# Six tiles' LayerNorm moments on ScalarE, one stack's fixed rows copied by GpSimd, and the first batch's clipping moved ahead

## The chip, the cores and the metric

The kernel runs on one core of a Trainium2 chip (trn2). Times are device microseconds of one execution. Of the kernel before, two timed executions are known, 198.06 and 200.39 us (median 199.23), and one profiled execution of 198.09 us.

## The reference

For each of 8 batches of 256 tokens with 256 features:

```
xn  = (x - mean(x)) / sqrt(var(x) + 1e-5)              # LayerNorm without weights
q, k, v = split(xn @ Wqkv + bqkv)                      # 16 heads of 16
scores[k, q] = (k . q) / 4, and -10000 added where k comes after q
attn = softmax over q of each k's row; out[q] = sum over k of attn[k, q] * v[k]
ffn = fp8_round(clip(xn / s, -448, 448)) * s @ (w8 * w_scale).T
y   = x + out @ Wo + bo + ffn
```

What the change touches: the mean and the variance of each token, the masking and offset terms that the score product carries, and the fp8 rounding of `xn` (scaled, clipped, and rounded by adding and subtracting a big number made from its exponent).

## The kernel before

Tokens lie on the 128 partitions; a batch is two tiles, so `x_all` holds 16 tiles of 128x256. The attention runs through three stages per batch. **First**, `xn` is transposed (`xT`), projected to q and k, and each of q and k is split into three bf16 parts (part 0 on ScalarE, the rest and parts 1 and 2 on VectorE or GpSimd in `split`). DMAs of SyncE scatter the parts into a "stack": 96 rows of products (6 blocks of 16), and under them 32 rows from row 96 on (`ROW_MAX`), which hold fixed numbers (ones, powers of two for the causal mask) and, for q, three rows for the row maximum. There are 3 stacks, used in turn by batches; `fixed_in_stack(i)` copies the 32 fixed rows into stack i, `to_stack(b)` the 12 blocks of batch b. **Second** (`phase1`), one matmul per head and part of the square gives masked scores, VectorE takes the row maxima (`maxima(b, i)`, six per batch, each a reduction of 1024 elements from PSUM), negates and splits them (`negate_and_split`: four small instructions after maxima 2 and again after maxima 5), TensorE transposes them, ScalarE copies them (`max_out`), and a DMA of SyncE writes them into the q stack (`max_to_stack`). **Third** (`phase2`), the same product again with the maximum subtracted, ScalarE's exponentials, GpSimd's zeroing of the upper triangle (`causal`), and the product with v.

The order of work on each engine is written out by hand: a prologue, and then `all_steps` calls `run(st)` for steps n = -1 (`FIRST`) to 8. Step n does phase 2 of batch n, phase 1 of batch n+1, and the projections and splits of batch n+2. So the prologue prepares q and k of batches 0 and 1, the first step does phase 1 of batch 0 alone, and step 0 begins with phase 1 of batch 1 and phase 2 of batch 0. Engines work in order and are tied by semaphores (`wait_ge`); VectorE's and GpSimd's helper `link` makes an engine wait for its own last instruction.

In the prologue VectorE takes each tile's moments with `bn_stats` and joins them with `bn_aggr` (`moments`, `variances`), in three groups of tiles: batch 0, batch 1, and the 12 tiles of batches 2 to 7. `std` comes from ScalarE (`square_roots`), and `inverse_std` finishes it, for the last group at the end of the first step, just ahead of `normalise(2, 0)`. The fp8 path is `clip_x` (two passes over 512 elements), `magnitude_x` (two more) on VectorE and `round_x` (four instructions) on GpSimd. For batch 0 the clipping stands at the end of VectorE's prologue and the magnitude in the first step, between maxima 1 and 2. GpSimd's prologue ends with `split(1)` for q and k, `round_x(0, 0)` and `residual(0)`.

SyncE issues every DMA, in order: the inputs; then `fixed_in_stack(0)`, `to_stack(0)`, `fixed_in_stack(1)`, `to_stack(1)`, `fixed_in_stack(2)`; then in the steps the row maxima (`max_to_stack`), the outputs and the later batches' blocks. PE's `phase1(b, 0)` waits for the stack's DMAs (`stack_full`).

Of the kernel before, what the change touches and what calls it, by code (L numbers as in the profile page):

```python
# [27 lines left out]
ALU = mybir.AluOpType  # L28
# [9 lines left out]
P = 128  # L38
B = 8
# [13 lines left out]
PARTS = 3  # L53

# [86 lines left out]
def build(nc, x, wqkv, bqkv, wo, bo, w8, w8_scale, in_scale, out):  # L141
    ctx = ExitStack()
    with ctx:
        def sb(name, shape, dt=F32):
            return ctx.enter_context(nc.sbuf_tensor(name, shape, dt))
# [4 lines left out]
        def sem(name):  # L150
            return ctx.enter_context(nc.semaphore(name))
# [36 lines left out]
        mean_var = sb("mean_var", [P, NT, 2])  # L188
        var_eps = sb("var_eps", [P, NT])
# [52 lines left out]
        floor_ready = sem("floor_ready")  # L242

# [50 lines left out]
        def stack_full(b):  # L294

            turns = b // STACKS
            return 16 * (FIXED_DMAS + BLOCK_DMAS * (turns + 1) + turns)
# [28 lines left out]
        def _(sp):  # L326
# [4 lines left out]
            def fixed_in_stack(i):  # L331

                for dst, rows in ((k_stack, fixed_k), (q_stack, fixed_q)):
                    sp.dma_start(dst[ROW_MAX:ROW_MAX + FIXED_ROWS, i],
                                 rows[:].rearrange("r t p -> r (t p)").unsqueeze(1).to_broadcast([FIXED_ROWS, H, S])
                                 ).then_inc(stack_landed[i], 16)
# [72 lines left out]
            fixed_in_stack(1)  # L409
# [11 lines left out]
        def _(pool):  # L421
# [102 lines left out]
            round_x(0, 0)  # L524
            pool.wait_ge(out_bias_ready, 1)
# [7 lines left out]
        def _(act):  # L533
# [43 lines left out]
            def max_out(b, par, half, bk):  # L577

                c = 2 * b + half
                act.wait_ge(neg_step, NEG * c + NEG)  # L580
                wait(act, masked_ready, 2 * (b - 1))
                act.activation(e_sb[:, par, :, HALF * half:HALF * half + HALF], e_arg[:, half], ACT.Exp,
                               scale=SCALE).then_inc(e_ready, 1)
                act.wait_ge(max_mm, c + 1)
                wait(act, max_landed[half], 16 * b)
                src = bank[bk].ap() if bk else ps1[:]
                act.activation(max_rows[:, half, :], src.bitcast(BF16)[0:PARTS * HALF, 0:S],
                               ACT.Copy).then_inc(max_rows_ready, 1)

# [29 lines left out]
            def run(st):  # L619
# [30 lines left out]
                if st.has(1):  # L650
                    max_out(n + 1, 1 - p, 0, "B")
# [27 lines left out]
            square_roots(2)  # L679
# [4 lines left out]
        def _(dve):  # L684
            steps = [0]

            def link(ins, s=dve_chain):

                steps[0] += 1
                ins.then_inc(s, 1)  # L690
                dve.wait_ge(s, steps[0])
# [5 lines left out]

            def variances(g):
                lo, hi = X_GROUPS[g]
                for t in range(lo, hi):  # L700
                    ins = dve.bn_aggr(mean_var[:, t, :], stats[:, t, :])
                link(ins)
                dve.tensor_scalar(var_eps[:, lo:hi], mean_var[:, lo:hi, 1], EPS, None, ALU.add).then_inc(init_dve, 1)
# [156 lines left out]
            def run(st):  # L860
# [14 lines left out]
                if st.like == FIRST:  # L875
                    dve.wait_ge(w8_mm, 1)
                    dve.tensor_copy(w8T[:], pso[:, 0, 1].bitcast(BF16).rearrange("p (k o) -> p k o", k=KT)).then_inc(w8T_ready, 1)
                    magnitude_x(0, 0)
# [63 lines left out]
            at, last = X_GROUPS[2]  # L942
# [5 lines left out]
            moments(at, at + 5)  # L948
            rest1(1, 1, "q", "B")
            moments(at + 5, at + 8)  # L950
            rest1(1, 1, "k", "A")
            fp8_weight()
            dve.wait_ge(bias_mm, 1)
            dve.tensor_copy(bv_T[:], pso[:, 0, 0].rearrange("p (k m) -> p k m", k=KT)).then_inc(bv_T_ready, 1)
            link(moments(at + 8, last))
            variances(2)
# [6 lines left out]
            clip_x(0, 0)  # L963
# [4 lines left out]
        def _(pe):  # L968
# [15 lines left out]
            def phase1(st, b, par, i):  # L984
# [9 lines left out]
                if i == 0:  # L994
                    pe.wait_ge(stack_landed[b % STACKS], stack_full(b))
                if j == 0:
# [333 lines left out]
```

## Time and profile before

| | |
|---|---|
| median of the timed executions | 199.23 us (198.06 and 200.39) |
| the profiled execution's own time | 198.09 us |
| its span in the trace | 196.1 us (2.0 us lie around it) |
| TensorE matmul busy | 175.0 us, 89% |
| VectorE, GpSimd, ScalarE busy | 163.1, 122.8, 98.9 us |
| TensorE's share of the chain that ended last | 69% |
| DMA traffic | 20.35 MB |

The span counts from the first instruction of the trace to the last, the times in the rows further down from the same start. A busy share is an average: the first 58 us, in which the pipeline fills, and the rest have different limits. In a timeline row, "x2" joins two instructions, and the bracket says how long the engine sat idle before and what ended that. An instruction's length there includes time that it was held after it had been started.

### The profile page before, as it was taken

The page shows a single profiled execution, that of the slowest core. Times are in us where ns is not written, and L with a number is a line of the kernel's source. Part 1 is how long each engine was busy: PE and PEld are TensorE (multiplying, and loading weights), DVE is VectorE, ACT ScalarE, POOL GpSimd, SP SyncE. Part 2 cuts the span into 40 slices and gives each one's busy share as a digit, 9 for nine tenths or more (in the row PEclk, how much of TensorE's full clock was granted, in tenths as well). Part 3 has the DMA queues.
Part 4 walks back from the last instruction along what each step waited for, and adds up shares of the span by engine and source line. Part 5 has one row for each costly group of instructions (what it writes and reads, how often), then busy time and mean ns, then how long its engine had stood idle before and what let it go on. Part 6 is the DMA issues. An engine that isn't in the chain of part 4 may idle for free.

```text
span 196.1 us, 4708 instructions
## 1 busy us (share of the span) xinstructions
PE 175.0 (89%) x1677; PEld 137.2 (70%) x1677; DVE 163.1 (83%) x348; ACT 98.9 (50%) x171; POOL 122.8 (63%) x245
## 2 busy tenths in 40 slices
PE   4597648399989999999999999999999998989994
PEld 4476446278667878787878786878787877667572
DVE  2899989977989899889988998899889988981543
ACT  2624230146547744764466455655465645736921
POOL 7730704414996599459944995399629974873810
PEclk9979966669999999999999999999999999999999
DMA  5699999702540362127212641164106410001003
GB/s 166 177 330 213 219 209 227 140 0 62 156 112 3 89 187 59 55 68 190 78 57 61 162 112 58 38 179 120 53 23 175 137 57 3 3 3 56 3 3 107
DMA packets 23689, 20.35 MB, mean 104 GB/s; under 512 B 2563, under 2 KB 23411, under 8 KB 23667
## 3 DMA queue, kind: packets, MB, share of 16 engines
q1 hardware_dynamic: 23667, 20.06, 40.3%
q8 instruction: 14, 0.23, 0.5%
q14 instruction: 8, 0.07, 0.1%
HBM read 3.48 MB, written 2.10 MB: 28 GB/s over the span
## 4 chain that ended last, share of the span: by engine, by line
PE 69%; DVE 8%; DMA 8%; SPq 4%; issue 3%; POOL 3%; ACT 2%; DVEq 0%; ACTq 0%
PE bankB L1077 8%; PE pso L1052 7%; PE ps L1027 7%; PE bankA L1144 6%; PE bankA L1077 5%; DMA k_stack<-k_parts 4%; PE bankB L1085 4%; SPq L367 4%; PE ps L1004 3%; PE ps L1006 3%; PE pso L1058 3%; PE ps L999 3%; PE ps L1032 3%; DVE row_max L770 3%; DMA q_stack<-max_rows 2%
## 5 line engine op out<-in xcount | busy, mean ns | idle before, releaser
L474 POOL TENSOR_SCALAR_AFFINE_SELECT probs<-probs 128x256 f32<-128x256 f32 x128 | 54.7, 458 | 41.2 <-ACT probs L544 41.0
L770 DVE TENSOR_REDUCE row_max<-ps 128x4 f32<-128x1024 f32 (+1 forms) x48 | 58.2, 1216 | 10.4 <-PE ps L1006 9.8
L544 ACT ACTIVATE probs<-ps 128x1024 f32<-128x1024 f32 x48 | 49.0, 1024 | 30.4 <-PE ps L1027 24.3
L1004 PE MATMUL ps<-k_stack,q_stack 96*128 96x128 bf16 x128 | 19.5, 229 | 2.0 <-DVE row_max L770 2.0
L1027 PE MATMUL ps<-q_stack,k_stack 99*128 99x256 bf16 x128 | 20.0, 282 | 0.5 <-DMA q_stack<-max_rows 0.5
L1006 PE MATMUL ps<-k_stack,q_stack 125*128 125x128 bf16 x128 | 19.4, 228 | 0.0
L1077 PE MATMUL bankB<-xT,wqk_sb 128*128 128x256 f32 x64 | 17.3, 418 | 1.4 <-ACT xT L594 1.4
L1052 PE MATMUL pso<-probs,v_sb 128*32 128x256 f32 x256 | 17.3, 385 | 0.0
L999 PE MATMUL ps<-k_stack,q_stack 125*128 125x128 bf16 x128 | 11.1, 236 | 5.8 <-DMA k_stack<-k_parts 3.8
L1085 PE MATMUL bankB<-wqkv_sb,xT 128*128 128x256 f32 x64 | 15.3, 381 | 0.6 <-DVE q_rest L795 0.6
L484 POOL TENSOR_TENSOR x_sum<-x_clip,x_big 128x256 f32<-128x256 f32 x16 | 11.3, 725 | 7.1 <-DVE x_big L759 7.1
L1077 PE MATMUL bankA<-xT,wqk_sb 128*128 128x256 f32 x64 | 15.5, 384 | 0.0
L1004 PEld LDWEIGHTS ps<-k_stack,q_stack 96*128 96x128 bf16 x128 | 13.0, 103 | 3.4 <-DVE row_max L770 2.9
L1077 PEld LDWEIGHTS bankB<-xT,wqk_sb 128*128 128x128 f32 x64 | 12.5, 206 | 3.9 <-ACT xT L594 1.0
L999 PEld LDWEIGHTS ps<-k_stack,q_stack 125*128 125x128 bf16 x128 | 9.3, 106 | 8.0 <-DVE row_max L770 3.3
L568 ACT ACTIVATE o_raw<-pso 128x512 f32<-128x512 f32 x15 | 9.0, 597 | 10.9 <-PE pso L1058 10.9
L1006 PEld LDWEIGHTS ps<-k_stack,q_stack 125*128 125x128 bf16 x128 | 13.2, 103 | 1.3 <-issue 0.3
L1144 PE MATMUL bankA<-wo_sb,oT 128*128 128x256 f32 x56 | 13.7, 381 | 0.0
L1027 PEld LDWEIGHTS ps<-q_stack,k_stack 99*128 99x128 bf16 x128 | 11.3, 100 | 2.7 <-DMA q_stack<-max_rows 0.8
L1085 PEld LDWEIGHTS bankB<-wqkv_sb,xT 128*128 128x128 f32 x64 | 11.5, 190 | 2.3 <-issue 1.0
L496 POOL TENSOR_TENSOR xb<-x_all,out_bias 128x256 f32<-128x256 f32 x16 | 11.4, 731 | 2.1 <-DVE out_bias L914 2.1
L1077 PEld LDWEIGHTS bankA<-xT,wqk_sb 128*128 128x128 f32 x64 | 11.7, 190 | 1.3
(146 smaller groups left out, 350.3 us busy)
## 6 DMA issues: line engine op xcount, KB each, us to landing
q_stack<-q_parts SPq DMA_DIRECT2D x48, 128.0 KB
k_stack<-k_parts SPq DMA_DIRECT2D x48, 128.0 KB
out_dram<-y SPq DMA_DIRECT2D x7, 256.0 KB, 2.1
x_all<-in_L_attn_x_dram SPq DMA_DIRECT2D x1, 1536.0 KB, 8.9
k_stack<-fixed_k SPq DMA_DIRECT2D x3, 256.0 KB
q_stack<-fixed_q SPq DMA_DIRECT2D x3, 256.0 KB
x_all<-in_L_attn_x_dram SPq DMA_DIRECT2D x2, 256.0 KB, 3.2
wqkv_sb<-in_L_attn_Wqkv_dram SPq DMA_DIRECT2D x1, 512.0 KB, 3.9
```

Of the source, the lines that this page charges most:

```text
L474: ins = pool.affine_select(out=v[:, lo:lo + 2], in_=v[:, lo:lo + 2], compare_op=ALU.is_ge, fill=0.0, base=0, pattern=[[0, 2], [1, P]], cha ...
L496: ins = pool.tensor_tensor(xb[:, t], x_all[:, TB * b + t, :], out_bias[:], ALU.add)
L544: act.activation(probs[:, i, :], ps[:], ACT.Exp, scale=SCALE).then_inc(exp_done, 1)
L770: dve.tensor_reduce(dst, src, AX_X, ALU.max).then_inc(max_done, 1)
L999: mm = pe.matmul(ps[:, h * P:h * P + P], q_stack[0:K_MAX, b % STACKS, hh, 0:P], k_stack[0:K_MAX, b % STACKS, hh, 0:P], start=True, stop=True)
L1004: pe.matmul(ps[:, h * S:h * S + P], q_stack[0:PROD, b % STACKS, hh, P:S], k_stack[0:PROD, b % STACKS, hh, 0:P], start=True, stop=True)
L1006: mm = pe.matmul(ps[:, h * S + P:h * S + S], q_stack[0:K_MAX, b % STACKS, hh, P:S], k_stack[0:K_MAX, b % STACKS, hh, P:S], start=True, sto ...
L1027: mm = pe.matmul(ps[:, h * S:h * S + S], k_stack[0:K_SOFT, b % STACKS, hh, 0:P], q_stack[0:K_SOFT, b % STACKS, hh, :], start=True, stop=True)
L1052: mm = pe.matmul(pso[32 * q:32 * q + 32, half, j, :], v_sb[:, par, 0, HALF * half + 4 * j + q, :], pr[:, q * S:q * S + S], start=(j == 0), ...
L1077: mm = pe.matmul(dst[:, m * S:m * S + S], wqk_sb[:, k, col:col + P], xT[:, par, k, :], start=(k == 0), stop=(k == KT - 1))
L1085: mm = pe.matmul(dst[:, t * D:t * D + D], lhsT[:, k, t * P:t * P + P], rhs[:, k, :], start=(k == 0), stop=(k == KT - 1))
L1144: mm = pe.matmul(dst[:, t * D:t * D + D], oT[:, 1 - st.par, k, t * P:t * P + P], wo_sb[:, k], start=(k == 0 and t == 0), stop=(k == KT - 1 ...
```

## The change

ScalarE takes the moments of tiles 10 to 15: per tile a copy scaled by -1/256 with a running sum (minus the mean), and then a square with that as bias and a running sum. VectorE turns these into means and variances with two small instructions (`from_act`), and `variances(2)` moves from the prologue into the first step, behind maxima 1 and `w8T`, in the place where `magnitude_x(0, 0)` stood. `clip_x(0, 0)` and `magnitude_x(0, 0)` move forward in VectorE's prologue, and so do the two instructions of `fp8_weight`, ahead of `rest1(1, 1, "k")`. ScalarE's `square_roots(2)` moves from the prologue into the first step, followed by the copy of the row maxima, and only then the small exponential, which used to stand ahead of it.

`fixed_in_stack(1)` is dropped from SyncE. In its place GpSimd, after `round_x(0, 0)`, writes the fixed rows of stack 1 with 8 copies (4 for k, 4 for q, each 32 partitions x 4 heads x 256, bf16), and PE's first `phase1` of batch 1 waits for all 8. The other transfers keep their order.

```diff
+ACT_TILES = (5 * TB, B * TB)
...
+        act_mean = sb("act_mean", [P, NT])
+        act_sum = sb("act_sum", [P, NT])
+        act_out = sb("act_out", [P, NT - ACT_TILES[0], D])
...
         def stack_full(b):
 
             turns = b // STACKS
-            return 16 * (FIXED_DMAS + BLOCK_DMAS * (turns + 1) + turns)
+            fixed = 0 if b % STACKS == 1 else FIXED_DMAS
+            return 16 * (fixed + BLOCK_DMAS * (turns + 1) + turns)
...
             fixed_in_stack(0)
             to_stack(0)
-            fixed_in_stack(1)
             to_stack(1)
             fixed_in_stack(2)
             all_steps(sp, run)
...
             round_x(0, 0)
+            pool.wait_ge(quant_pool, 2)
+            for dst, rows in ((k_stack, fixed_k), (q_stack, fixed_q)):
+                for h in range(0, H, 4):
+                    pool.tensor_copy(dst[ROW_MAX:ROW_MAX + FIXED_ROWS, 1, h:h + 4],
+                                     rows[:].rearrange("r t p -> r (t p)").unsqueeze(1).to_broadcast([FIXED_ROWS, 4, S])
+                                     ).then_inc(fixed_copied, 1)
+            pool.wait_ge(fixed_copied, 2 * H // 4)
             pool.wait_ge(out_bias_ready, 1)
...
-            def max_out(b, par, half, bk):
-
+            def floor_out(b, par, half):
                 c = 2 * b + half
                 act.wait_ge(neg_step, NEG * c + NEG)
                 wait(act, masked_ready, 2 * (b - 1))
                 act.activation(e_sb[:, par, :, HALF * half:HALF * half + HALF], e_arg[:, half], ACT.Exp,
                                scale=SCALE).then_inc(e_ready, 1)
+
+            def rows_out(b, half, bk):
+                c = 2 * b + half
                 act.wait_ge(max_mm, c + 1)
                 wait(act, max_landed[half], 16 * b)
                 src = bank[bk].ap() if bk else ps1[:]
                 act.activation(max_rows[:, half, :], src.bitcast(BF16)[0:PARTS * HALF, 0:S],
                                ACT.Copy).then_inc(max_rows_ready, 1)
+
+            def max_out(b, par, half, bk):
+                floor_out(b, par, half)
+                rows_out(b, half, bk)
+
+            def moments():
+
+                act.wait_ge(x_landed[2], 16)
+                for t in range(*ACT_TILES):
+                    ins = act.activation(act_out[:, t - ACT_TILES[0]], x_all[:, t, :], ACT.Copy, scale=-1.0 / D,
+                                         accum_out=act_mean[:, t:t + 1])
+                ins.then_inc(act_means, 1)
+                act.wait_ge(act_means, 1)
+                for t in range(*ACT_TILES):
+                    ins = act.activation(act_out[:, t - ACT_TILES[0]], x_all[:, t, :], ACT.Square, bias=act_mean[:, t:t + 1],
+                                         accum_out=act_sum[:, t:t + 1])
+                ins.then_inc(act_squares, 1)
...
-                if st.has(1):
+                if st.like == FIRST:
+                    square_roots(2)
+                    rows_out(0, 0, "B")
+                    floor_out(0, 0, 0)
+                elif st.has(1):
                     max_out(n + 1, 1 - p, 0, "B")
...
             values_out(0, 0)
-            square_roots(2)
+            moments()
...
+            def aggregate(lo, hi):
+                for t in range(lo, hi):
+                    ins = dve.bn_aggr(mean_var[:, t, :], stats[:, t, :])
+                return ins
+
+            def from_act(lo, hi):
+                dve.wait_ge(act_squares, 1)
+                dve.tensor_scalar(mean_var[:, lo:hi, 0], act_mean[:, lo:hi], -1.0, None, ALU.mult)
+                link(dve.tensor_scalar(mean_var[:, lo:hi, 1], act_sum[:, lo:hi], 1.0 / D, None, ALU.mult))
+
             def variances(g):
                 lo, hi = X_GROUPS[g]
-                for t in range(lo, hi):
-                    ins = dve.bn_aggr(mean_var[:, t, :], stats[:, t, :])
-                link(ins)
+                if g < 2:
+                    link(aggregate(lo, hi))
+                else:
+                    link(aggregate(lo, ACT_TILES[0]))
+                    from_act(*ACT_TILES)
                 dve.tensor_scalar(var_eps[:, lo:hi], mean_var[:, lo:hi, 1], EPS, None, ALU.add).then_inc(init_dve, 1)
...
                     dve.tensor_copy(w8T[:], pso[:, 0, 1].bitcast(BF16).rearrange("p (k o) -> p k o", k=KT)).then_inc(w8T_ready, 1)
-                    magnitude_x(0, 0)
+                    variances(2)
...
-            at, last = X_GROUPS[2]
+            at = X_GROUPS[2][0]
             rest1(0, 0, "q", "B")
             split(dve, 0, 0, "q")
             rest1(0, 0, "k", "A")
             split(dve, 0, 0, "k")
             dve.wait_ge(x_landed[2], 16)
-            moments(at, at + 5)
+            clip_x(0, 0)
+            moments(at, at + 2)
             rest1(1, 1, "q", "B")
-            moments(at + 5, at + 8)
+            fp8_weight()
+            magnitude_x(0, 0)
             rest1(1, 1, "k", "A")
-            fp8_weight()
             dve.wait_ge(bias_mm, 1)
             dve.tensor_copy(bv_T[:], pso[:, 0, 0].rearrange("p (k m) -> p k m", k=KT)).then_inc(bv_T_ready, 1)
-            link(moments(at + 8, last))
-            variances(2)
+            link(moments(at + 2, ACT_TILES[0]))
...
             dve.wait_ge(floor_ready, 1)
-            clip_x(0, 0)
             all_steps(dve, run)
...
                 if i == 0:
                     pe.wait_ge(stack_landed[b % STACKS], stack_full(b))
+                    if b == 1:
+                        pe.wait_ge(fixed_copied, 2 * H // 4)
```

## Rows read from the trace of the kernel before

**Rows 1.** The chain of waits, in order of time (start us, us, what); first 58 us.

```profile
20.91 6.30 DMA k_stack<-k_parts
...
31.91 1.24 DVE row_max L770
35.06 4.51 DMA q_stack<-max_rows
39.63 1.04 PE ps L1027 x4
...
47.38 1.85 POOL probs L474 x4
...
55.25 2.44 DMA k_stack<-k_parts
```

**Rows 2.** Busy time by stretch: stretch, its length, engines, granted TensorE clock, DMA, GB/s.

```profile
36.30:38.00 1.70, 0.00 (x0) 0.00 (x0) 1.70 (x4) 0.00 (x0) 1.03 (x2) 0.50 0.76 131
...
43.00:44.00 1.00, 1.00 (x7) 0.72 (x6) 1.00 (x2) 0.77 (x1) 0.00 (x0) 0.98 0.00 0
```

**Rows 3.** Timeline of VectorE: start us, us, instruction, count; prologue to step 0.

```profile
17.99 1.73 DVE L695 BATCH_NORM_STATS2 stats<-x_all 128x6 f32<-128x256 f32 x5
...
21.40 0.86 DVE L795 SCALAR_TENSOR_TENSOR k_rest<-bankA,bqk_col,k_parts 128x256 f32<-128x256 f32 x2
22.17 0.81 DVE L741 TENSOR_TENSOR w_bits<-w_mag,w_sign 128x512 uint16<-128x512 uint16 x1
23.01 0.59 DVE L742 TENSOR_SCALAR w_bf<-w_bits 128x512 bf16<-128x512 f16 x1
...
25.27 0.91 DVE L701 BATCH_NORM_AGGREGATE mean_var<-stats 128x2 f32<-128x6 f32 x12
...
28.39 2.35 DVE L770 TENSOR_REDUCE row_max<-ps 128x8 f32<-128x1024 f32 x2 [0.58 <-PE ps L999]
...
30.99 0.42 DVE L756 TENSOR_SCALAR x_exp<-x_clip 128x512 int32<-128x512 int32 x1
...
36.81 1.21 DVE L770 TENSOR_REDUCE row_max<-ps 128x4 f32<-128x1024 f32 x1
...
39.70 1.22 DVE L770 TENSOR_REDUCE row_max<-ps 128x8 f32<-128x1024 f32 x1
```

**Rows 4.** Timeline of GpSimd, prologue and first step.

```profile
20.70 0.62 POOL L304 TENSOR_SCALAR q_parts<-q_rest 128x512 bf16<-128x512 f32 x1 [9.41 <-DVE q_rest L795]
...
23.54 1.30 POOL L307 TENSOR_TENSOR k_parts<-k_rest,k_parts 128x256 bf16<-128x256 f32 x2
...
31.95 1.41 POOL L484 TENSOR_TENSOR x_sum<-x_clip,x_big 128x256 f32<-128x256 f32 x2 [7.11 <-DVE x_big L759]
```

**Rows 5.** The costliest groups of the page: busy us, mean ns.

```profile
L474 POOL TENSOR_SCALAR_AFFINE_SELECT probs<-probs 128x256 f32<-128x256 f32 x128 | 54.7, 458 | 41.2 <-ACT probs L544 41.0
```

**Rows 6.** Timeline of GpSimd and VectorE around the first `negate_and_split`.

```profile
33.43 1.45 POOL L489 TENSOR_TENSOR xq<-x_sum,x_big 128x256 bf16<-128x256 f32 x2
33.51 0.70 DVE L784 TENSOR_SCALAR e_arg<-neg 128x16 f32<-128x16 f32 x1
...
34.22 2.34 DVE L770 TENSOR_REDUCE row_max<-ps 128x8 f32<-128x1024 f32 x2
```

**Rows 7.** The same around the `negate_and_split` of 49.73 us.

```profile
49.73 0.16 DVE L779 SCALAR_TENSOR_TENSOR neg<-row_max,neg_floor 128x16 f32<-128x16 f32 x1
49.90 1.32 POOL L307 TENSOR_TENSOR q_parts<-q_rest,q_parts 128x256 bf16<-128x256 f32 x2
49.93 0.67 DVE L782 TENSOR_TENSOR neg<-neg 128x16 f32<-128x16 f32 x1
50.52 0.16 DVE L784 TENSOR_SCALAR e_arg<-neg 128x16 f32<-128x16 f32 x1
50.63 0.61 DVE L786 TENSOR_TENSOR neg<-neg 128x16 f32<-128x16 f32 x1
```

**Rows 8.** Timeline of ScalarE, its last work before the first step.

```profile
22.70 0.60 ACT L561 ACTIVATE v_sb<-bankB 128x512 f32<-128x512 f32 x1 [1.80 <-PE bankB L1085]
```

More of the change, by code:

```diff
@@ L242, in build @@
         floor_ready = sem("floor_ready")
+        fixed_copied = sem("fixed_copied")
+        act_means, act_squares = sem("act_means"), sem("act_squares")
         const_ready, pool_chain = sem("const_ready"), sem("pool_chain")
```

## The prediction

> **What bounds the kernel now.** I read the page's busy shares first, then the chain of waits, then the timelines of the first 58 us. In the steady part TensorE is full and carries the chain; the change adds nothing there. It can act only while the pipeline fills, up to the start of phase 1 of batch 2 at about 57.8 us, and what it gains or loses there moves everything behind. In that stretch the chain runs [rows 1]: the last block of batch 0's stack lands at 27.21; VectorE and TensorE alternate over the six maxima; the row maxima go out at 35.06 and land at 39.57; phase 2 of batch 0 starts at 39.63; then exponentials, GpSimd's `causal` and splits, the DMAs of batch 2. The reader should see two parallel tracks between 28 and 40 us. One is the DMA of row maxima, 4.51 us for a small transfer, because stack traffic is queued in front (the DMA engines are still 0.76 busy in 36.3 to 38.0) [rows 1, 2]. The other is VectorE: it waited only 0.58 us before its first maximum, and its sixth ends at 38.02 [rows 3], which is what frees phase 1 of batch 1, ahead of phase 2 in TensorE's order. The second is only about half a microsecond shorter: 38.02 plus one phase 1 of about 1 us is 39.1, against 39.57.
>
> **The change, part by part.**
>
> *SyncE loses two DMAs of 256 KB.* At 131 GB/s, the low rate of [rows 2], 0.5 MB is 4 us of queue; with the queue full the rate was higher, so I take some 2.4 us. They stood behind batch 0's blocks, so the landing at 27.21 stays. The row maxima would land near 37.2 instead of 39.57. What is late next is VectorE's track, so the worth is the difference of the tracks, 0.5 us, and no more (lower end 0).
>
> *VectorE's prologue* loses six `bn_stats` (5 take 1.73, so 2.1) and all of the twelve `bn_aggr` (0.91), and takes in two passes of `magnitude_x` (0.42 each) [rows 3]. It ends some 2 us earlier, in front of a wait for a DMA. Worth nothing.
>
> *The order inside it* matters for GpSimd. `rest1` of q keeps its time (clip 0.9 and two statistics 0.7 in place of 1.73), so GpSimd's split of q starts at 20.70 as before. `rest1` of k, which ran 21.40 to 22.26, now stands behind `fp8_weight` (0.81 + 0.59) and the magnitude (0.85) instead of three statistics (1.0): 20.4 + 1.4 + 0.85 gives 22.7, with some waiting for GpSimd 23.1, so it ends near 24.0, and GpSimd's split of k (0.62 + 1.30) near 26.1 in place of 24.84 [rows 3, 4]. SyncE needs that split for its last DMAs only after 28 us, so it costs nothing there. `round_x(0, 0)`, formerly at 31.95, follows directly: 1.41 + 1.45, to 29.1 [rows 4, 6]. The copies start then.
>
> *GpSimd's eight copies*, 1024 bf16 elements each. The trace has no such copy. The nearest row is the one-input pass over 512 elements, 0.62 [rows 4]; doubled with its fixed part once (about 0.2) it gives 1.04. Lower end: 0.62, if pairs of bf16 go as one word. Upper ends: 4 x 0.458 = 1.83 by the affine select [rows 5], 4 x 0.705 = 2.8 by the two-input sum [rows 4]. I take 1.04, from the instruction that is nearest in kind. So the copies run 29.1 to 37.4. TensorE needs them when VectorE's sixth maximum ends, 38.02 or later; the added wait costs nothing up to about 1.1 us per copy, and more if VectorE itself is late. `residual(0)` behind them waits for `out_bias` near 37 anyway.
>
> *What the copies do to VectorE* is the term that decides. [Rows 7] show it: while GpSimd runs two 0.66 us instructions from 49.90, a 16-element `tensor_tensor` of VectorE takes 0.67 and ends with the first, the next instruction slips through in 0.16, and the one after takes 0.61 and ends with the second. In [rows 6] a 16-element `tensor_scalar` takes 0.70 and ends as GpSimd's first `xq` instruction does. The same small forms take 0.16 where they are free. So each GpSimd instruction can hold one small VectorE instruction (two SBUF inputs, or a one-input pass) until its end, and one more slips through. The maxima, which read PSUM, keep 1.2 us throughout. Until now GpSimd was idle up to 31.95 and had 2.9 us of such work; now it is busy without a gap from 29.1 to 37.4, with instructions half as long again, beside VectorE's critical stretch.
> - `variances(2)` in place of the magnitude: out 0.9 [rows 3]; in six `bn_aggr` 0.46, half a copy's rest 0.5, a second hold 1.04, small instructions 0.2, together 2.2: **+1.3** (+0.2 if nothing is held, +2.4 with one more hold).
> - the first `negate_and_split`: it ran from 33.14 to 34.22, 1.08 with one hold [rows 1, 6]. Now half a copy's rest 0.5, two holds 2.08, the rest 0.15, together 2.7: **+1.6** (-0.5 without holds).
> - so the fourth maximum starts near 37.1 instead of 34.22, about when the copies end. That end is also the cap on what holds can cost. Behind it the first step runs as before: sixth maximum ends near 40.9.
>
> The Trainium skill ("SBUF — State Buffer", section "Who interferes with whom") says that GpSimd shares VectorE's second port pair, that whoever has it keeps it for the whole instruction and the other fully blocks, and that `tensor_reduce` never contends. The trace agrees on the hold and on the maxima; it differs in the instruction that slips through at 50.52. By the strict rule every one of the seven small instructions would be held, and the sum would run into the cap, about 0.6 more than mine.
>
> *ScalarE's twelve passes* start when `values_out` ends at 23.30 [rows 8]. A 512-element pass is 0.60; at that price for 256 elements they end at 30.5, and VectorE asks for them at 31.5. Running sums are in no row; lower end half of it, 26.9. Above 0.68 each, VectorE waits. The table load for the exponential falls behind the maxima's copy and is covered until the first exponentials, near 43. Cost nothing. The copy of the row maxima ahead of the small exponential saves at most 0.1.
>
> **Sum.** VectorE's track +2.9: phase 1 of batch 1 starts near 40.9. The row maxima, ready 2.9 later with the queue long empty, land near 40.1, so phase 2 of batch 0 follows without its wait: -0.5, and the transposes of batch 2 wait for VectorE's normalisation, shifted by 2.9 to about 42.6 [rows 3], which takes back 0.2. Together +2.6. From there the chain hands it on one to one. The profiled execution took 198.09 (span 196.1 and 2.0 around it); 198.1 + 2.6 = **200.7**. The two timed runs, 198.06 and 200.39, lie at and above it, so the median 199.23 is 1.1 over my base. 2% (4 us) is about what a measurement of this kernel can tell from no change.
>
> **Rivals.**
> - *The holds do not bite* (copies at 0.62 end at 34.1, before the row maxima are split; or they let VectorE through). VectorE's track is then +0.3 by six `bn_aggr` and three small instructions against the magnitude, the DMA wait is worth 0.5: 198.0, not slower than before. For it: cheap bf16; against: [rows 6, 7]. 0.25.
> - *The copies are slow*, at TensorE's wait on `fixed_copied`. It decides above 1.47 us each, (40.9 - 29.1) / 8. At 1.83 they end at 43.8; the holds also grow (variances +2.5, splitting +3.7) and take the sixth maximum to 44.2: +6.2 less 0.4, 203.9, slower by over 2%. At 2.8 it would be 211. 0.13.
> - *ScalarE is late*: at 0.84 a pass it ends at 33.4, VectorE waits 1.3 beyond the hold it would have had anyway: 202.0. 0.05.
> - *The clock helps*: TensorE has 0.50 of its clock, the 1.2 GHz level, in 36.3 to 38.0, after idling, and the full one, 2.4 GHz, again only by 43 to 44 [rows 2]. If the freed wait of 0.5 us brings the full clock back sooner and no hold bites, about 1.5 us: 196.6. 0.05.
>
> **Numbers.** My case 0.52, at 200.7, itself 199.3 to 202.2 by the variances' and splitting's ends. The range 197.3 to 203.3 takes in the first and third rival and leaves out the clock and most of the slow copies. Slower by over 2%: slow copies and a tail of my case, 0.18; faster by over 2%: 0.02.
>
> **What would show it.** GpSimd's copies: 1.0 us each, from 29 to 37.5. VectorE's `var_eps`, `neg` and `e_arg` of the first step at 0.5 to 1.1 instead of 0.16, each ending with a copy. The fourth maximum at 37 against 34.2. The row maxima landing in about 2 us. No wait of TensorE on GpSimd. Phase 2 of batch 0 at 42.0. I am wrong if the small instructions stay at 0.2 beside the copies, if the copies take 0.6 or 1.8, or if a later wait swallows the shift before phase 1 of batch 2.

## The result, and the profile after

The changed kernel takes 200.28 us in the median of 43 executions (198.85 to 203.44), the kernel before 198.07 in the median of 42; the ratio is 1.0108, 95% interval 1.0087 to 1.0129. So it is slower by 1.1%, 2.1 us, inside the 2% that was called no change, and clearly above nothing. Forecast was 200.7, +2.6 on the profiled execution of before. The profiled execution after took 200.57 us and has a span of 198.9 us against 196.1. Some executions of every kernel are over 1.5% longer than its fastest and are left out of all ratios here; the profile of e4 below is of such an execution, so one time of it is left out of the table.

The time is lost between the first and the fourth maximum of batch 0. VectorE's timeline of the changed kernel (start us, us, instruction, count):

```profile
29.57 2.36 DVE L818 TENSOR_REDUCE row_max<-ps 128x8 f32<-128x1024 f32 x2 [2.73 <-PE ps L1048]
31.84 0.41 DVE L925 COPY w8T<-pso 128x512 bf16<-128x512 bf16 x1
32.18 0.50 DVE L736 BATCH_NORM_AGGREGATE mean_var<-stats 128x2 f32<-128x6 f32 x6
32.71 0.93 DVE L741 TENSOR_SCALAR mean_var<-act_mean 128x6 f32<-128x6 f32 x1
33.54 0.16 DVE L742 TENSOR_SCALAR mean_var<-act_sum 128x6 f32<-128x6 f32 x1
33.73 0.90 DVE L751 TENSOR_SCALAR var_eps<-mean_var 128x12 f32<-128x12 f32 x1
34.53 1.21 DVE L818 TENSOR_REDUCE row_max<-ps 128x4 f32<-128x1024 f32 x1
35.78 0.81 DVE L827 SCALAR_TENSOR_TENSOR neg<-row_max,neg_floor 128x16 f32<-128x16 f32 x1
36.62 0.95 DVE L830 TENSOR_TENSOR neg<-neg 128x16 f32<-128x16 f32 x1
37.49 0.16 DVE L832 TENSOR_SCALAR e_arg<-neg 128x16 f32<-128x16 f32 x1
37.60 0.18 DVE L834 TENSOR_TENSOR neg<-neg 128x16 f32<-128x16 f32 x1
37.69 2.35 DVE L818 TENSOR_REDUCE row_max<-ps 128x8 f32<-128x1024 f32 x2
```

And GpSimd's timeline beside it:

```profile
28.15 1.41 POOL L495 TENSOR_TENSOR xq<-x_sum,x_big 128x256 bf16<-128x256 f32 x2
29.63 3.98 POOL L534 COPY k_stack<-fixed_k 32x1024 bf16<-32x1024 bf16 x4
33.55 3.99 POOL L534 COPY q_stack<-fixed_q 32x1024 bf16<-32x1024 bf16 x4
```

A copy takes 1.04 us and the next one starts 0.98 after it, so the copies end at about 30.67, 31.65, 32.63, 33.61, 34.59, 35.58, 36.56 and 37.54. The instruction on six numbers a partition at 32.71 ends at 33.64, the one at 33.73 at 34.63, the one at 35.78 at 36.59, the one at 36.62 at 37.57: each just behind the end of a copy. Free, such forms take 0.16 to 0.18. The maxima beside the same copies keep 1.2 us. The first to the fourth maximum took 5.83 us before [rows 3, 6] and take 8.12 now; the fourth starts 0.15 behind the last copy.

TensorE's timeline shows what follows, in place of the 39.63 of [rows 1]:

```profile
41.56 1.03 PE L1048 MATMUL ps<-k_stack,q_stack 125*128 125x128 bf16 x8 [1.56 <-DVE row_max L818]
42.38 1.06 PE L1076 MATMUL ps<-q_stack,k_stack 99*128 99x256 bf16 x4
```

Phase 1 of batch 1 waits for VectorE's sixth maximum, not for the copies; phase 2 of batch 0 follows without its wait for the row maxima, 2.75 us later than before. (The row maxima are issued at 38.66, and the DMA engines have moved them by about 40.4.) Phase 1 of batch 2 starts at 60.52 against 57.82 (58.80 in a second profile of the kernel before), and from there both kernels run alike.

ScalarE was ready in time. Its timeline:

```profile
24.44 0.41 ACT L613 ACTIVATE act_out<-x_all 128x256 f32<-128x256 f32 x1
24.75 0.19 ACT L613 ACTIVATION_READ_ACCUMULATOR act_out<-x_all 128x1 f32 x1
...
29.44 0.49 ACT L618 ACTIVATE act_out<-x_all,act_mean 128x256 f32<-128x256 f32 x1
29.84 0.19 ACT L618 ACTIVATION_READ_ACCUMULATOR act_out<-x_all,act_mean 128x1 f32 x1
...
38.26 0.37 ACT L602 ACTIVATE max_rows<-bankB 24x256 bf16<-24x256 bf16 x1 [3.39 <-PE bankB L1146]
```

Its twelve passes and the reads of the running sums end at 30.03, 2.7 us before VectorE uses them.

### The profile page after: what moved, and what is told of

It reads as the page before. It is cut to its first block, busy times and chain, and to the rows that moved or that the text cites. A ratio compares the mean times of both kernels' runs of the same rounds, so it can differ in the third digit from the quotient of the medians.

```text
span 198.9 us, 4731 instructions
## 1 busy us (share of the span) xinstructions
PE 177.4 (89%) x1677; PEld 138.4 (70%) x1677; DVE 162.6 (82%) x338; ACT 104.0 (52%) x195; POOL 130.7 (66%) x253
## 4 chain that ended last, share of the span: by engine, by line
PE 73%; DVE 14%; DMA 5%; issue 3%; SPq 2%; ACT 1%; DVEq 0%
PE bankB L1126 8%; PE pso L1101 8%; PE ps L1076 7%; PE bankA L1126 7%; DVE row_max L818 6%; PE bankA L1193 6%; PE bankB L1134 5%; PE ps L1048 4%; PE pso L1107 3%; PE ps L1053 3%; DMA k_stack<-k_parts 3%; PE ps L1055 3%; PE ps L1081 3%; SPq L374 2%; PE bankB L1160 2%
## 5 line engine op out<-in xcount | busy, mean ns | idle before, releaser
L1126 PE MATMUL bankA<-xT,wqk_sb 128*128 128x256 f32 x64 | 16.6, 405 | 0.0
L1055 PEld LDWEIGHTS ps<-k_stack,q_stack 125*128 125x128 bf16 x128 | 13.4, 104 | 1.3 <-issue 0.3
L1048 PEld LDWEIGHTS ps<-k_stack,q_stack 125*128 125x128 bf16 x128 | 8.6, 100 | 7.7 <-issue 3.5
L1126 PEld LDWEIGHTS bankA<-xT,wqk_sb 128*128 128x128 f32 x64 | 12.6, 205 | 1.8
L566 ACT ACTIVATE q_parts<-bankB,bqk_col 128x256 bf16<-128x256 f32 x16 | 6.7, 470 | 10.6 <-PE bankB L1126 10.6
```

The lines of the kernel that those rows point to most:

```text
L1048: mm = pe.matmul(ps[:, h * P:h * P + P], q_stack[0:K_MAX, b % STACKS, hh, 0:P], k_stack[0:K_MAX, b % STACKS, hh, 0:P], start=True, stop=True)
L1055: mm = pe.matmul(ps[:, h * S + P:h * S + S], q_stack[0:K_MAX, b % STACKS, hh, P:S], k_stack[0:K_MAX, b % STACKS, hh, P:S], start=True, sto ...
L1126: mm = pe.matmul(dst[:, m * S:m * S + S], wqk_sb[:, k, col:col + P], xT[:, par, k, :], start=(k == 0), stop=(k == KT - 1))
```

## The experiments

The theory at the start: GpSimd's copies hold VectorE's small instructions (H). Rivals: the variances' place in the first step costs by itself (P), and the opening of the program runs slower (S). After the first four runs H was sharpened to C: VectorE's fourth maximum comes when the last copy ends, or when VectorE's own work is done, if that is later. In the code cuts below, lines in plain words stand for several lines of code. The table gathers what the traces of all runs show (us from the start of each span); ratios are to the kernel before, timed together with the variant, with their 95% intervals.

| kernel | first maximum | last copy of GpSimd ends | fourth maximum | phase 1 of batch 2 | ratio |
|---|---|---|---|---|---|
| before | 28.39 | none | 34.22 | 57.82 | 1 |
| before, second profile (e5) | 29.66 | none | 35.49 | 58.80 | |
| changed | 29.57 | 37.54 | 37.69 | 60.52 | 1.0108 (1.0087 to 1.0129) |
| changed, again (e1) | 27.94 | 37.02 | 37.05 | 60.09 | 1.0106 (1.0039 to 1.0172) |
| rows by DMA (e2) | 27.14 | none | 32.40 | 56.97 | 1.0012 (0.9970 to 1.0055) |
| rows by DMA, again (e12) | 28.22 | none | 33.48 | 58.33 | 0.9997 (0.9953 to 1.0041) |
| 16 copies (e3) | 30.13 | 38.01 | 37.96 | 60.16 | 1.0133 (1.0053 to 1.0214) |
| moments on VectorE (e4) | 29.99 | 37.46 | 37.41 | left out | 1.0120 (1.0055 to 1.0185) |
| four copies (e6) | 26.78 | 33.12 | 33.48 | 56.92 | 0.9944 (0.9893 to 0.9996) |
| copies early (e7) | 30.82 | 19.78 | 36.19 | 58.92 | 1.0161 (1.0073 to 1.0249) |
| copies unused (e9) | 28.75 | 37.15 | 37.17 | 60.47 | 1.0096 (1.0052 to 1.0139) |
| rows by ScalarE (e8) | 29.23 | none | 34.45 | 57.27 | 0.9939 (0.9900 to 0.9979) |
| rows by ScalarE, again (e11) | 28.07 | none | 32.89 | 57.03 | 0.9911 (0.9870 to 0.9952) |
| and early bias product (e10) | 28.21 | none | 32.33 | 55.18 | 0.9874 (0.9825 to 0.9924) |

### The changed kernel again (e1)

> The changed kernel once more, beside the three variants of this call. Both theories: 1.011 of the kernel before (1.009 to 1.013). Theory H (holds): the span from the start of the first maximum to the start of the fourth is 8.1 us against 5.8 before, with the copies of 1.0 us running from the end of the fp8 rounding. Theory S (start): the unchanged opening, from the first x to the first q part, runs 1.2 us later in the profile of the changed kernel; if that belongs to the change, it is there again; if it is chance, it comes and goes in both kernels.

1.0106. First to fourth maximum 9.11 us, more than the 8.1 expected: the first maximum came 1.6 us sooner than in the first profile and the fourth only 0.6. What stayed is the distance from the last copy (0.03). That was the first hint that the copies' end, not a sum of holds, sets the fourth maximum. The slow opening of theory S was there again. It is this: up to about 16 us TensorE works off the same code more slowly, so that the first projections of q and k (`xT`, `wqk_sb`) end at 15.9 to 16.4 in place of 14.5 to 14.8. More on it under "What stays open".

### The rows by DMA (e2, e12)

```diff
-            GpSimd's 8 copies and the waits on fixed_copied
             to_stack(0)
+            fixed_in_stack(1)
             to_stack(1)
```

> Stack 1's fixed rows come by SyncE's two DMAs again, GpSimd copies nothing; ScalarE's moments, the late variances and the early clipping stay. Theory H: GpSimd is idle beside VectorE's critical stretch, so the variances take 1.1 us instead of 2.6 and negate_and_split 0.6 instead of 1.9; first to fourth maximum 5.3 to 5.5 us; the row maxima again wait behind stack traffic (4 us and more), so the time is that of before, 0.998 to 1.002. Rival P (place): what costs is the variances' work and its wait for ScalarE in the first step, whatever GpSimd does; then it stays at 1.006 or more.

1.0012, as H expected, and in the second run 0.9997. VectorE's timeline of e2:

```profile
29.74 0.50 DVE L730 BATCH_NORM_AGGREGATE mean_var<-stats 128x2 f32<-128x6 f32 x6
30.27 0.17 DVE L735 TENSOR_SCALAR mean_var<-act_mean 128x6 f32<-128x6 f32 x1
...
30.55 0.17 DVE L745 TENSOR_SCALAR var_eps<-mean_var 128x12 f32<-128x12 f32 x1
...
31.89 0.17 DVE L821 SCALAR_TENSOR_TENSOR neg<-row_max,neg_floor 128x16 f32<-128x16 f32 x1
```

All small instructions are at 0.16 or 0.17, the variances take 0.9 (29.74 to 30.63), first to fourth maximum 5.26. The variances' late place costs nothing that can be measured: P falls. But VectorE's track is 0.6 us shorter than before's, and the time does not show it. Where that went is in the chain of waits of e2 (start us, us, what):

```profile
34.08 3.77 DMA q_stack<-max_rows
...
37.89 1.04 PE ps L1068 x4
...
41.81 3.08 PE bankB L1118 x8
```

The row maxima, copied by ScalarE at 33.22, are issued only at 34.08, because SyncE is still issuing the stack's transfers, and then wait 3.8 us behind that traffic. And the q projection of batch 2 takes 3.08 us where it took about 2 before, because it runs at the lower of TensorE's two clock levels (granted 0.50, 1.2 GHz). The stretches of e2 (stretch, its length, busy time of TensorE, its weight loads, VectorE, ScalarE, GpSimd, then granted clock, DMA share, GB/s):

```profile
43.00:44.00 1.00, 1.00 (x3) 0.77 (x3) 0.00 (x0) 0.00 (x0) 0.38 (x2) 0.50 0.00 0
44.00:45.00 1.00, 1.00 (x9) 0.80 (x8) 0.00 (x0) 0.08 (x1) 0.00 (x0) 0.95 0.05 12
```

The full clock comes back at 44, against 43 before [rows 2], although phase 2 of batch 0 started 1.7 us sooner. So about one microsecond of an earlier start is given back by the clock. In the second profile of this kernel (e12) the same projection takes 2.77.

This kernel has the opening of the kernel before: the first projections of q and k end at 14.8, GpSimd's split of q starts at 20.38, and `round_x` ends at 28.01, so copies behind it would have started at about 28.05, not at 29.63.

### Copies half as long (e3)

```diff
-                for h in range(0, H, 4):
+                for h in range(0, H, 2):
```

> The same rows in 16 copies of 512 elements instead of 8 of 1024. Theory H: a hold lasts to the end of the running copy, so each is half as long (0.5 to 0.6): the variances 1.6 us instead of 2.6, negate_and_split 1.4 instead of 1.9, the fourth maximum 1.0 to 1.5 us sooner, the time 1.004 to 1.007. The copies together 9 to 10 us instead of 8, to 39, still before TensorE asks. Rival P: no change, 1.011. A rival in which a hold costs the same each time and more instructions mean more holds: 1.011 or above.

Missed: 1.0133, no gain. VectorE's and GpSimd's timelines of e3:

```profile
33.27 0.33 DVE L741 TENSOR_SCALAR mean_var<-act_mean 128x6 f32<-128x6 f32 x1
33.50 0.65 DVE L742 TENSOR_SCALAR mean_var<-act_sum 128x6 f32<-128x6 f32 x1
33.51 4.50 POOL L534 COPY q_stack<-fixed_q 32x512 bf16<-32x512 bf16 x8
...
35.86 0.51 DVE L827 SCALAR_TENSOR_TENSOR neg<-row_max,neg_floor 128x16 f32<-128x16 f32 x1
...
37.40 0.64 DVE L834 TENSOR_TENSOR neg<-neg 128x16 f32<-128x16 f32 x1
37.96 2.34 DVE L818 TENSOR_REDUCE row_max<-ps 128x8 f32<-128x1024 f32 x2
```

Each hold is half as long, as H said, but now nothing slips through: seven small instructions meet a copy in place of four (0.33 to 0.65 each). A copy of 512 is followed by the next after 0.56, not 0.50, so all end at 38.0, and the fourth maximum with them. The stack also landed late in this profile (first maximum at 30.13), so the trace does not separate the shorter holds from the later start; the ratio says only that nothing was won.

### The moments on VectorE again (e4)

```diff
-            moments()                          # ScalarE
+            square_roots(2)
...
-                    variances(2)               # first step
...
-            link(moments(at + 2, ACT_TILES[0]))
+            link(moments(at + 2, B * TB))
+            variances(2)
```

> All twelve tiles' statistics and the variances are VectorE's again, in its prologue; GpSimd's copies and the early clipping and magnitude stay. Theory H: only negate_and_split meets the copies; the first step has neither the variances nor the magnitude between maxima 2 and 3; the fourth maximum starts 2.0 to 2.6 us sooner against the first than in the changed kernel, of which the longer prologue takes back up to 0.5: 0.999 to 1.003. Rival P expects the same here; what tells the two apart is the run with the rows by DMA.

Missed: 1.0120. With the variances out of the first step the fourth maximum should have come 2 us sooner. One part of the miss is the prologue, whose added length was put at up to 0.5: TensorE began phase 1 of batch 0 at 26.39, but VectorE was busy until 29.96 and took the first maximum at 29.99. That alone does not set the fourth maximum: with a free splitting (0.5, as in e2) it would have started near 34.3. VectorE's timeline of e4 shows what took it:

```profile
33.84 0.70 DVE L825 SCALAR_TENSOR_TENSOR neg<-row_max,neg_floor 128x16 f32<-128x16 f32 x1
34.58 0.95 DVE L828 TENSOR_TENSOR neg<-neg 128x16 f32<-128x16 f32 x1
35.45 1.07 DVE L830 TENSOR_SCALAR e_arg<-neg 128x16 f32<-128x16 f32 x1
36.42 1.07 DVE L832 TENSOR_TENSOR neg<-neg 128x16 f32<-128x16 f32 x1
37.41 2.34 DVE L816 TENSOR_REDUCE row_max<-ps 128x8 f32<-128x1024 f32 x2
```

Now all four instructions of the splitting are held, one by each of the four copies that were left, until the last ends at 37.46, three microseconds beyond that. Taking held work out of the first step only moved the holds to other work. This and e3 gave theory C: while GpSimd still has copies, VectorE gets one or two small instructions per copy through, and it had enough of them on its path to reach the end of the copies in every one of these kernels.

### The kernel before, profiled again (e5)

> The kernel before, unchanged, profiled once more. If the slow opening (the first projections of q and k in 6.6 us instead of 5.3, the first stack landing near 28.7 instead of 27.2) is chance, it can show here too; if it belongs to the change, it does not. One execution alone does not settle it; it adds one profile to the count.

The opening was as in the first profile of before: the two projections end at 14.78, against 14.53 there. The first stack landed 1.3 us later all the same (phase 1 of batch 0 at 28.61 against 27.34), and the profiled time was 199.08. Landing times of the same program differ by that much, so shifts of one microsecond between two single traces say nothing.

### Four copies (e6)

```diff
-            for dst, rows in ((k_stack, fixed_k), (q_stack, fixed_q)):
+            for dst, rows in ((q_stack, fixed_q),):
...
             to_stack(0)
+            # k rows of stack 1: one DMA of SyncE
             to_stack(1)
```

> Stack 1's k rows come by DMA, its q rows by four GpSimd copies. The law that the first four runs suggest (theory C): VectorE's fourth maximum starts where GpSimd's last copy ends, or where its own work is done, whichever is later. The copies then end near 33.1 instead of 37.0 with a first maximum at 27.9; the variances are held (2.1 us of holds), negate_and_split almost not, so the fourth maximum starts 7.0 us after the first instead of 9.1, a gain of about 2 us on the changed kernel before TensorE's clock and the row maxima's queue take their share: 1.000 to 1.005. If instead the number of held instructions or ScalarE's wait decides, more than half of the 2.1 us stays lost and the time is 1.007 or more.

0.9944 (0.9893 to 0.9996), outside the range expected, on the good side. The last copy ends at 33.12, the held instruction of the splitting at 33.15, and then the rest is free, as VectorE's timeline shows:

```profile
32.34 0.81 DVE L830 SCALAR_TENSOR_TENSOR neg<-row_max,neg_floor 128x16 f32<-128x16 f32 x1
33.18 0.17 DVE L833 TENSOR_TENSOR neg<-neg 128x16 f32<-128x16 f32 x1
...
33.48 2.35 DVE L821 TENSOR_REDUCE row_max<-ps 128x8 f32<-128x1024 f32 x2
```

First to fourth maximum 6.70 (expected 7.0). Four microseconds less of copying moved the fourth maximum from 37.05 (e1) to 33.48. This kernel has the slow opening, as the changed one has (its projections end at 15.91, in e1 at 15.89), and its copies start at the same time (29.13 and 29.11). So between these two the opening is no part of the difference. What differs is four copies against one DMA of 256 KB, and the ratio falls from 1.0106 and 1.0108 to 0.9944.

### The copies early (e7)

```diff
             pool.wait_ge(v_ones_ready, 1)
+            GpSimd's 8 copies
...
             round_x(0, 0)
-            GpSimd's 8 copies
```

> The moments and variances on VectorE in the prologue; GpSimd's eight copies moved to its idle stretch from 11.3 to 19.3 us, ahead of the splits; early clipping stays. Theory C: the holds move to VectorE's splits of batch 0, which are held until about 19.3 to 20.5 (18.05 free), so the last DMAs of batch 0 go up to 1 or 2 us later and the first maximum with them; behind it the first step is free of holds (fourth maximum 4.3 us after the first) and the DMA queue is shorter. 0.996 to 1.005. A rival, that GpSimd's copies cost nothing anywhere but in the first step, gives 0.99 to 0.995.

In the kernel that ran, other than the text above says, the moments stayed on ScalarE and the variances in the first step, as in the changed kernel. Missed: 1.0161. The holds did go to VectorE's prologue: three small passes over the fp8 weight take 1.15, 1.01 and 1.12 us in its timeline where they took 0.43, 0.29 and 0.29, the normalisation of batch 1 takes 2.12 in place of 0.73, VectorE's work on batch 0's q starts at 17.94 in place of 13.90, and the first maximum starts at 30.82, with no idle time of VectorE before it. The first step is free of holds (5.37 from first to fourth maximum). The profiled execution (198.96 us, span 197.2) was the fastest of the six (median 200.74), so its trace explains less of the loss than the ratio shows; that the copies cost there too is shown, how much of it sums to 1.6% is not.

### The copies without a reader (e9)

```diff
 (e2, the rows by DMA, and)
+            GpSimd's 8 copies, to memory that is free at the time
```

> The kernel with the rows by DMA, plus the eight GpSimd copies at their place, written to memory that nobody reads before it is overwritten; TensorE's wait on them stays, as in the changed kernel. Theory C: what costs is that the copies run beside VectorE, not who needs them: fourth maximum at the end of the last copy (near 37), the loss of the changed kernel back: 1.008 to 1.014, a little worse than it, since the DMA queue is longer too. If instead the rows' late readiness or the shorter DMA queue made the difference, it stays at 1.001 to 1.004.

1.0096 against 0.9997 for the same kernel without them (e12), timed together, intervals 1.0052 to 1.0139 and 0.9953 to 1.0041. GpSimd's and VectorE's timelines of e9:

```profile
33.16 3.99 POOL L536 COPY probs<-fixed_q 32x1024 bf16<-32x1024 bf16 x4
...
36.11 1.07 DVE L834 TENSOR_SCALAR e_arg<-neg 128x16 f32<-128x16 f32 x1
...
37.17 2.34 DVE L820 TENSOR_REDUCE row_max<-ps 128x8 f32<-128x1024 f32 x2
```

The fourth maximum starts at 37.17, the last copy ends at 37.15. Nothing reads these copies; the rows come by DMA. So it is shown that GpSimd's doing the copies brings the loss back, whoever needs them. How much of it is the holds alone this pair does not show: the slow opening is in e9's profile as well (21.53 for GpSimd's split of q, against 20.35 in e12), and it starts the copies, and so ends them, about one microsecond later.

### The rows by ScalarE (e8, e11)

```diff
             for b in range(2): ...
+            moments()
             values_out(0, 0)
-            moments()
+            square_roots(2)
+            5 copies of 32x1024 by ScalarE
...
                 if st.like == FIRST:
-                    square_roots(2)
                     rows_out(0, 0, "B")
+                    3 copies of 32x1024 by ScalarE
                     floor_out(0, 0, 0)
```

and `variances(2)` at the end of VectorE's prologue; GpSimd copies nothing.

> Stack 1's fixed rows are written by ScalarE (5 of 8 pieces ahead of the row maxima's copy, 3 behind it), its moments go ahead of values_out, and VectorE takes the variances in its prologue. Theory H/C: ScalarE holds nobody, so every small VectorE instruction of the first step takes 0.17; fourth maximum 4.2 to 4.4 us after the first against 5.8 before, the row maxima land in about 2 us, phase 2 of batch 0 starts 2 to 2.5 us sooner than before, of which TensorE's clock gives back 1 as in the run with the rows by DMA: 0.992 to 0.997. A rival in which any engine's copying beside VectorE slows it gives 1.005 or more.

0.9939 and 0.9911. ScalarE's timeline of e8:

```profile
27.88 3.89 ACT L617 ACTIVATE k_stack<-fixed_k 32x1024 bf16<-32x1024 bf16 x4
31.68 1.04 ACT L617 ACTIVATE q_stack<-fixed_q 32x1024 bf16<-32x1024 bf16 x1
```

The same copies cost about the same time on ScalarE (3.89 for four). The small instructions of the first splitting take 0.17 each (33.94 to 34.45), but ScalarE stood between two copies just then; that its copies hold nobody is seen in e10. The fourth maximum came 5.22 and 4.82 us after the first, not 4.3: VectorE waited 0.77 in e8 and 0.36 in e11 for TensorE, which in e8 had 2.02 us of the bias product in between, at a granted clock of 0.50, its lower level. Both intervals lie below 1, so this version is faster than the kernel before as well as the changed one.

### And the bias product early (e10)

```diff
             mm.then_inc(w8_mm, 1)
+            bias_product()                     # TensorE, was behind phase 1, part 1
...
             link(ins)
             variances(2)
+            w8T copy and out_bias              # VectorE, were in the first step
             dve.wait_ge(floor_ready, 1)
```

> On top of the kernel with the rows by ScalarE: TensorE's bias product, VectorE's w8T copy and its out_bias move from the first step into the prologue, where TensorE is idle ahead of the first phase 1 and VectorE waits for it. VectorE's path in the first step loses two instructions of 0.41 and the wait of 0.77 behind the bias product (fourth maximum 3.6 to 4.3 us after the first); six maxima end 1.2 to 1.6 us sooner. If nothing else binds: 0.984 to 0.990. A rival: TensorE's clock, at its lower level after the stack's landing, gives it back, since less work is between; then 0.992 to 0.996.

0.9874, median 195.15; first to fourth maximum 4.12. It is the fastest of all, though its interval and that of e11 (0.9870 to 0.9952) overlap. Here the splitting does run beside a copy of ScalarE, and none of its four instructions is held, as ScalarE's and VectorE's timelines show:

```profile
31.50 1.04 ACT L617 ACTIVATE q_stack<-fixed_q 32x1024 bf16<-32x1024 bf16 x1
31.82 0.17 DVE L831 SCALAR_TENSOR_TENSOR neg<-row_max,neg_floor 128x16 f32<-128x16 f32 x1
32.12 0.17 DVE L836 TENSOR_SCALAR e_arg<-neg 128x16 f32<-128x16 f32 x1
```

TensorE's timeline names what is late next:

```profile
36.72 1.01 PE L1050 MATMUL ps<-k_stack,q_stack 125*128 125x128 bf16 x8 [2.08 <-ACT q_stack L617]
```

Phase 1 of batch 1 now waits for ScalarE's last copy; the maxima were done at 35.90.

## Why the prediction was right, point by point

**What bounds the kernel.** Right: the two tracks to 38.02 and 39.57 are what moved. That batch 0's landing would stay at 27.21 can't be told from single traces: phase 1 of batch 0 begins at 27.34 and 28.61 in the two profiles of before, at 28.82 and 27.20 in the two of the changed kernel.

**SyncE's two DMAs.** Right: the row maxima were there by about 40.4 (forecast 40.1) and caused no wait, and the worth was capped by VectorE's track. The runs with the rows by DMA show the same transfer at 3.8 us again.

**VectorE's prologue.** Right: 2.73 us of idle time in front of the first maximum.

**GpSimd's start and price.** The price was right: 1.04 for a copy, 0.98 from one to the next. The start, 29.63 against 29.1, was right by luck. With the opening of the kernel before, which the forecast assumed, the same order on VectorE lets `round_x` end at 28.01 and 27.97 (e2, e12), so the estimate of that order was about one microsecond too late. The slow opening, which was not foreseen, adds 1.0 to 1.6 us and makes up for it. So the forecast end of the copies, 37.4 against 37.54, came out of two errors.

**The holds.** The mechanism was right: the held instructions are in the traces, and e9 against e12 and e6 against e1 show that the copies beside VectorE are what costs. The sizes: `variances(2)` took 2.35 with its sums (forecast 2.2); `negate_and_split` took 1.95 (forecast 2.7), since only its first two instructions were held. From first to fourth maximum 8.1 was measured, against 5.83 + 2.9 = 8.7 forecast; in e1 it was 9.1, so the sum of holds depends on when the first maximum comes. The term that was mis-sized is the splitting's +1.6, which was +0.9. In the first trace a first maximum that came 1.2 us later than before's more than made up for it. The cap that I named beside the sum, the end of the copies, was the better model: in the six profiles with copies behind `round_x` the fourth maximum lies between 0.05 ahead of and 0.36 behind it. The fourth maximum, forecast at 37.1, came at 37.69 and, in e1, at 37.05.

**The strict rule.** The Trainium skill ("SBUF — State Buffer", section "Who interferes with whom") says that the engine that has the shared ports keeps them for the whole instruction and the other fully blocks. The traces lie between: in e4 all four instructions of the splitting are held (0.70 to 1.07), in the changed kernel the ones at 33.54 and 37.49 go through in 0.16. Since the cap cuts the sum, the two readings differ by less than a run can tell.

**ScalarE.** Right, and cheaper than the bound: about 0.40 and 0.49 a tile in place of up to 0.60, done at 30.03 against 30.5 although they began at 24.44 and not at 23.30.

**The sum.** Forecast +2.6, measured +2.1 (1.08%, 0.9 to 1.3). Phase 2 of batch 0 was forecast at 42.0 and started at 42.38, and from there the shift went on one to one (2.75 there, 2.70 at phase 1 of batch 2) between these two traces. The base of 198.1 was one profiled execution; that it hit the median of before, 198.07, was luck.

**The rivals.** "The holds do not bite" falls with e2 and e9. Slow copies and a late ScalarE did not occur. The clock did not help, it took: where the holds were removed, the full clock came back at 44 (e2), and the q projection took 3.08 and 2.77 (e12) in place of 1.99. P, the variances' place, is ruled out by e2 and e12 at 1.00.

**What stays open.** The opening (theory S). TensorE's timelines of the kernel before and of the changed one, in the same code:

```profile
9.40 3.40 PE L1077 MATMUL bankB<-xT,wqk_sb 128*128 128x256 f32 x8 [0.63 <-ACT xT L594]
12.64 1.89 PE L1077 MATMUL bankA<-xT,wqk_sb 128*128 128x256 f32 x8
```

```profile
9.86 3.75 PE L1126 MATMUL bankB<-xT,wqk_sb 128*128 128x256 f32 x8 [0.58 <-ACT xT L626]
13.41 2.99 PE L1126 MATMUL bankA<-xT,wqk_sb 128*128 128x256 f32 x8
```

The slow form came in all six profiles of the five programs with GpSimd copies behind `round_x`, and in none of the eight other profiles, e7 with its early copies included. The copies begin only at 29 us, and I have no mechanism; no run tests one. The stretches of these six profiles give a granted clock of 1.00 there, though the same eight matmuls take 1.9 to 2.0 later, so the rows do not settle whether it is the clock. The landing of batch 0's stack hardly moves with it (phase 1 of batch 0 begins at 27.6 on average in the six, at 27.4 in the others without e7). GpSimd's work does: its split of q starts at 21.4 to 21.9, against 20.4 in e2 and e12, which have the same order on VectorE. Since the copies' end sets the fourth maximum, 1.0 to 1.6 us of its delay (3.5 us in the changed kernel's trace, 2.8 in e1's, against the first profile of before) goes with the opening and not with the copies' length. How the 2.1 us divide is not shown. The slow opening by itself is not the loss: e6 has it and is faster than before.

## What to carry to other kernels

Before work is given to an idle GpSimd, look at what VectorE does beside it. In these traces small VectorE instructions with two SBUF inputs, and small one-input passes, were held to the end of GpSimd's instruction, up to 1.07 us each, and a chain of them advanced at GpSimd's pace until its work was over. Splitting each of GpSimd's copies in two (e3) or taking VectorE's variances out of the stretch (e4) won nothing; fewer copies did (e6), and so did the same work on ScalarE (e8, e11). Price such a change by the time at which GpSimd's work ends, and take that time from a trace with the same order of work, since here the start of the copies moved by a microsecond for a reason that nobody foresaw. And a track that becomes shorter is worth only the distance to the next one, here a DMA queue, a bias product and the clock, each of which showed up as soon as the one ahead of it was gone.

## What the runs showed of the hardware

- A GpSimd copy of 32x1024 bf16 takes 1.04 us and the next starts 0.98 after it; for 32x512 it is 0.61 and 0.56. Only 32 of 128 partitions are in use. On ScalarE the 32x1024 copy takes 1.04 as well, and four take 3.89.
- Such a copy of GpSimd holds a VectorE instruction on six elements a partition for up to 1.06 us, one on 16 elements for up to 1.07. It does not hold a `tensor_reduce` from PSUM (2.36 for two, as without it), a copy out of PSUM (0.41) or `bn_aggr` (0.50 for six, in the changed kernel and in e2).
- The same copy on ScalarE holds none of these: the four instructions of the splitting take 0.17 beside it (e10).
- ScalarE's running sum adds an instruction of 0.19 that overlaps the passes before and after it: tiles of 128x256 follow each other at 0.40 us (copy) and 0.49 (square, with a bias from memory).
